# Plain fp32 products for k and q at the start and for f at the end, in an adaLN block on one core

## The edit

k and q of pairs 0 to 3 and f of pairs 28 to 31 become plain fp32 products of the unsplit operands, so ScalarE's and GpSimd's splitting of h for the first four pairs is left out, as is VectorE's subtraction for xd of the last four and the splitting of the last batch's weight. TensorE then waits for h, or for the copy of xd, itself. x of pairs 1 and 2 is loaded ahead of most weights. The orders of the steps in the slots of all four engines are written anew; TensorE's middle slot is nearly the old one begun at another place. The diff is cut to its core; the orders of the other engines, of which only the first lines of VectorE's start slot stand here, are changed in the same way.

```diff
+WHOLE = 4
...
+        xd_t = sb("xd_t", [P, DC, TOK])
...
             sp.dma_start(xin[:, 0], x_pairs[0]).then_inc(x_loaded[0], 16)
+            sp.dma_start(xin[:, 1], x_pairs[1]).then_inc(x_loaded[1], 16)
             for tile, r in ((k_bias, bk), (y_bias, bo)):
                 sp.dma_start(tile[:], r.rearrange("(a d) -> a d", a=1).to_broadcast([P, D])
                              ).then_inc(loaded["tiles"], 16)
             sp.dma_start(bq_t[:], bq.rearrange("(m p) -> p m", p=P), allow_slow_non_contiguous=True
                          ).then_inc(loaded["tiles"], 16)
+            sp.dma_start(xin[:, 2], x_pairs[2]).then_inc(x_loaded[2], 16)
+            sp.dma_start(wmod_sb[:, :, 2 * D:], wmod_v[:, :, 2 * D:]).then_inc(loaded["wmod_rest"], 16)
             sp.dma_start(wf[:], w_ffn.rearrange("(c p) n -> p c n", p=P)).then_inc(loaded["wf"], 16)
-            sp.dma_start(xin[:, 1], x_pairs[1]).then_inc(x_loaded[1], 16)
-            sp.dma_start(wmod_sb[:, :, 2 * D:], wmod_v[:, :, 2 * D:]).then_inc(loaded["wmod_rest"], 16)
-            for p in range(2, RING):
+            for p in range(3, RING):
...
             def h_low(at):
                 p, r = at.p, at.r
-                pool.wait_ge(S["hi_ready"], p + 1)
+                if isinstance(p, int) and p < WHOLE:
+                    return
+                pool.wait_ge(S["hi_ready"], p - WHOLE + 1)
                 g.tensor_tensor(h_lo[:, r % 4], h[:, r % RING], h_hi[:, r % 4].bitcast(F32), ALU.subtract
...
             def gated_weight_low(at):
                 b, bb = at.b, (at.r // PPB) % 2
+                if isinstance(b, int) and b == BATCH - 1:
+                    return
                 pool.wait_ge(S["wg_hi_ready"], b + 1)
...
             def h_high(at):
                 p, r = at.p, at.r
+                if isinstance(p, int) and p < WHOLE:
+                    return
                 act.wait_ge(S["h_ready"], p + 1)
...
                 act.wait_ge(S["xdt_psum"], p + 1)
                 if reused(p, 1):
                     act.wait_ge(S["f_psum"], p)
-                a.activation(xd_hi[:].rearrange("p c t -> p (c t)"), b_tr[:], ACT.Copy
+                whole = isinstance(p, int) and p >= NPAIR - PPB
+                a.activation((xd_t[:] if whole else xd_hi[:]).rearrange("p c t -> p (c t)"), b_tr[:], ACT.Copy
                              ).then_inc(S["xd_hi_ready"], 1)
...
             def project_k(at):
                 p, r = at.p, at.r
                 k = r % 4
-                if not reused(p, 1):
-                    pe.wait_ge(setup["w_lo"], 1)
-                pe.wait_ge(S["lo_ready"], p + 1)
+                whole = isinstance(p, int) and p < WHOLE
+                if whole:
+                    pe.wait_ge(loaded["wk"], 16)
+                    pe.wait_ge(S["h_ready"], p + 1)
+                else:
+                    if isinstance(p, int) and p == WHOLE:
+                        pe.wait_ge(setup["w_lo"], 1)
+                    pe.wait_ge(S["lo_ready"], p - WHOLE + 1)
                 pe.wait_ge(S["k_seeded"], p + 1)
                 for t in range(PAIR):
                     tok = slice(t * P, (t + 1) * P)
+                    if whole:
+                        last = project(b_k[:, t * D:(t + 1) * D],
+                                       [(h[:, r % RING, cc, tok], w_in[:, cc, D:2 * D]) for cc in range(DC)])
+                        continue
...
             def project_q(at):
...
                 for m in range(DC):
                     f = slice(m * P, (m + 1) * P)
+                    if whole:
+                        last = project(b_q[:, m * TOK:(m + 1) * TOK], [(w_in[:, cc, f], h[:, r % RING, cc]) for cc in range(DC)])
+                        continue
...
             def project_f(at):
                 p, r, b = at.p, at.r, at.b
                 kb = (r // PPB) % 2
-                pe.wait_ge(S["xd_lo_ready"], p + 1)
-                pe.wait_ge(S["wg_ready"], b + 1)
+                whole = isinstance(p, int) and p >= NPAIR - PPB
+                if whole:
+                    pe.wait_ge(S["xd_hi_ready"], p + 1)
+                    pe.wait_ge(S["w_gb_ready"], b + 1)
+                else:
+                    pe.wait_ge(S["xd_lo_ready"], p + 1)
+                    pe.wait_ge(S["wg_ready"], b + 1)
                 pe.wait_ge(S["f_seeded"], p + 1)
                 for t in range(PAIR):
                     tok = slice(t * P, (t + 1) * P)
+                    if whole:
+                        last = project(b_f[:, t * D:(t + 1) * D], [(xd_t[:, cc, tok], w_gb[:, cc]) for cc in range(DC)])
+                        continue
...
             def xd_low(at):
                 p = at.p
+                if isinstance(p, int) and p >= NPAIR - PPB:
+                    return
                 dve.wait_ge(S["xd_hi_ready"], p + 1)
...
             def slot(s):
-                s.pair(project_k, 4)
-                s.per_batch(m_product, 9)
-                s.pair(transpose_xd, 12)
-                s.pair(project_y, 9)
                 s.pair(transpose_x, 3)
                 s.pair(accumulate_g, 5)
                 s.pair(project_q, 5)
                 s.per_batch(transpose_g, 8)
                 s.pair(project_f, 12)
                 s.per_batch(kv_product, 8)
+                s.pair(transpose_xd, 11)
+                s.per_batch(m_product, 8)
+                s.pair(project_k, 3)
+                s.pair(project_y, 8)
 
             def start_slot(s):
-                s.per_batch(m_product, 9)
+                s.pair(project_f, 12)
+                s.pair(transpose_x, 3)
+                s.once(open_k, 2)
+                s.pair(transpose_xd, 11)
+                s.once(v_row, 3)
+                s.pair(project_y, 8)
+                s.per_batch(kv_product, 8)
+                s.per_batch(transpose_g, 8)
                 s.pair(project_q, 5)
+                s.pair(accumulate_g, 5)
+                s.once(open_q, 3)
                 s.once(modulation_columns, 0)
-                s.pair(transpose_xd, 12)
-                s.once(open_k, 0)
-                s.per_batch(kv_product, 8)
+                s.per_batch(m_product, 8)
+                s.pair(project_k, 3)
+                s.once(gate_rows, 3)
...
             def end_slot(s):
-                s.pair(transpose_xd, 12)
-                s.per_batch(m_product, 9)
-                s.pair(transpose_x, 3)
-                s.pair(project_y, 9)
-                if s.n > LAST + 3:
-                    keep_clock(8)
-                s.per_batch(kv_product, 8)
-                s.pair(project_q, 5)
                 s.pair(project_f, 12)
                 keep_clock(8)
                 s.per_batch(transpose_g, 8)
-                s.pair(project_k, 4)
+                s.per_batch(m_product, 8)
+                s.pair(project_q, 5)
+                s.per_batch(kv_product, 8)
+                s.pair(project_y, 8)
+                if s.n > LAST + 3:
+                    keep_clock(8)
+                s.pair(transpose_x, 3)
                 s.pair(accumulate_g, 5)
+                s.pair(project_k, 3)
+                s.pair(transpose_xd, 11)
...
             def start_slot(s):
-                s.once(v_row, 2)
+                s.pair(scales, 10)
+                s.pair(elu_k, 3)
+                s.pair(gained, 8)
+                s.pair(xd_low, 11)
+                s.pair(y_stats, 8)
+                s.pair(x_moments, 1)
+                s.pair(k_sums, 3)
+                s.chain(add_eps, 1)
+                s.pair(make_x1, 8)
+                s.pair(inverses, 10)
+                s.once(modulation, 1)
+                s.pair(y_moments, 8)
+                s.chain(refine, 1)
+                s.chain(refine_again, 1)
+                s.pair(block_max, 10)
+                s.chain(roots, 1)
...
```

More of the change, by code:

```diff
@@ L464, in slot @@
             def slot(s):
[L465 to L473, removed]
+                s.pair(dequantised, 8)
+                s.pair(h_low, 0)
+                s.pair(normalised_k, 1)
@@ L475, in start_slot @@
+                s.pair(h2_scaled, 7)
+                s.pair(h2_shifted, 7)
+                s.per_batch(gated_weight, 5)
+                s.pair(x_plus_shift, 4)
+                s.pair(quantised, 7)
+                s.per_batch(gated_weight_low, 8)
             def start_slot(s):
-                s.pair(h2_scaled, 8)
-                s.pair(x_plus_shift, 5)
                 s.once(bias_tiles, 0)
-                s.per_batch(gated_weight_low, 9)
-                s.pair(quantised, 9)
-                s.pair(h_low, 1)
@@ L482, in start_slot @@
[L482 to L485, removed]
-            def first_slot(s):
[L488 to L497, removed]
@@ L521, in _ @@
-            run(pool, start_slot, first_slot, slot, last_slot, end_slot, 9)
+                s.pair(dequantised, 8)
+                s.per_batch(gated_weight_low, 8)
+                s.pair(h_low, 0)
+                s.pair(h2_scaled, 7)
+                s.pair(normalised_k, 1)
+                s.pair(quantised, 7)
```

(250 more changed lines are left out.)

67 lines of the change are left out of this document (15 added, 52 removed).

## The program it belongs to

```python
# x is 8 x 1024 x 256; every weight is 256 x 256
mod = (silu(c) @ wmod).reshape(8, 6, 1, -1)         # sa, ca, ga, sb, cb, gb
h = layernorm(x) * (1 + ca) + sa
q = elu(h @ Wq + bq) + 1                            # 16 heads of 16
k = elu(h @ Wk + bk) + 1
k = k / sqrt(sum(k * k over the head) + eps)
v = h @ Wv + bv
attn = (q @ k.T) @ v                                # no softmax: linear attention
y = h + attn @ Wo + bo
x = x + ga * (layernorm(y) * gamma + beta)
h = layernorm(x) * (1 + cb) + sb
x = x + gb * (mx_quantised(h) @ mx_quantised(weight).T + bias)   # fp6 grid, blocks of 32
```

## The kernel as it stood

| What | Value |
|---|---|
| Time, median of 3 runs | 395.94 us (394.98 to 396.16) |
| The profiled execution | 397.67 us, span 395.9 us |
| PE busy | 358.9 us (91%) |
| DVE, ACT, POOL busy | 314.0, 295.1, 291.7 us |
| PE busy in 120 to 161 us | 40.45 of 41 us |
| PE busy in 20 to 44 us | 19.18 of 24 us |
| PE busy in 360 to 380 us | 16.49 of 20 us |

### Profiler output for the unedited kernel

One profiled execution on the slowest core, in us unless ns is written; L12 is line 12 of the kernel. 1 busy time (PEld: TensorE's weight loads), 2 busy tenths in 40 slices (PEclk: granted clock), 3 DMA queues, 4 the chain that ended last, 5 costly groups with the idle time before them and its releaser, 6 DMA issues.

```text
span 395.9 us, 8096 instructions
## 1 busy us (share of the span) xinstructions
PE 358.9 (91%) x2362; PEld 321.3 (81%) x2362; DVE 314.0 (79%) x1014; ACT 295.1 (75%) x621; POOL 291.7 (74%) x265
## 2 busy tenths in 40 slices
PE   4487779989999999999999999989999998988798
PEld 4156668879999989988999899989998987877576
DVE  2458784886999789987999799979998878688862
ACT  2367866887899889987998799978997875644331
POOL 5232337587799779887988879796988698778872
PEclk9999998999999999999999999999999999999999
DMA  6800020210111311131113111411221000210011
GB/s 197 337 0 3 5 108 26 108 27 1 55 55 53 134 55 55 55 133 57 53 55 132 54 53 53 132 53 42 64 100 61 25 21 18 99 52 31 26 53 56
DMA packets 13026, 26.71 MB, mean 67 GB/s; under 512 B 1680, under 2 KB 3256, under 8 KB 12992
## 3 DMA queue, kind: packets, MB, share of 16 engines
q1 hardware_dynamic: 11776, 25.23, 18.5%
q10 hardware_dynamic: 1088, 1.05, 0.8%
q0 software_dynamic: 128, 0.03, 0.1%
HBM read 17.87 MB, written 8.44 MB: 66 GB/s over the span
## 4 chain that ended last, share of the span: by engine, by line
PE 48%; POOL 18%; DVE 12%; issue 11%; ACT 5%; DMA 3%; SPq 1%; POOLq 1%; DVEq 0%; ACTq 0%
PE b_y L898 11%; PE b_k L898 7%; PE b_g L948 7%; PE b_q L898 6%; PE b_f L898 5%; POOL t L435 4%; POOL late L444 3%; PE b_tr L994 3%; POOL h_lo L393 3%; PE b_tr L921 2%; DMA xin<-in_L_attn_x_dram 2%; POOL late L420 2%; POOL late L427 2%; PE b_g L1034 2%; PE b_g L1046 2%
## 5 line engine op out<-in xcount | busy, mean ns | idle before, releaser
L393 POOL TENSOR_TENSOR h_lo<-h,h_hi 128x512 fp32r<-128x512 f32 x32 | 41.4, 1294 | 49.0 <-ACT h_hi L591 43.5
L948 PE MATMUL b_g<-xn,kn 128*128 128x257 f32 x256 | 60.9, 380 | 0.0
L898 PE MATMUL b_y<-m_sb,q_t 128*128 128x256 f32 x232 | 59.7, 380 | 0.0
L948 PEld LDWEIGHTS b_g<-xn,kn 128*128 128x128 f32 x256 | 46.3, 190 | 5.3
L413 POOL TENSOR_TENSOR late<-xin,bc 128x512 f32<-128x512 f32 x32 | 41.1, 1285 | 11.6 <-DMA bc<-bc_rows 11.6
L898 PE MATMUL b_k<-w_hi,h_hi 128*128 128x256 f32 x128 | 38.1, 298 | 9.4 <-POOL h_lo L393 5.2
L420 POOL TENSOR_TENSOR late<-late,bc 128x512 f32<-128x512 f32 x32 | 41.2, 1287 | 6.5 <-ACT late L551 6.5
L551 ACT ACTIVATE late<-late,shift,rstd 128x256 f32<-128x256 f32 x64 | 35.0, 594 | 11.6 <-DVE shift L1252 11.1
L898 PE MATMUL b_q<-h_hi,w_hi 128*128 128x256 f32 x128 | 42.2, 329 | 0.0
L898 PEld LDWEIGHTS b_y<-m_sb,q_t 128*128 128x128 f32 x232 | 39.6, 191 | 3.0
L427 POOL TENSOR_TENSOR late<-late,bc 128x512 f32<-128x512 f32 x32 | 41.0, 1283 | 0.6
(11 more groups left out here) (166 smaller groups left out, 1103.0 us busy)
## 6 DMA issues: line engine op xcount, KB each, us to landing
xin<-in_L_attn_x_dram SPq DMA_DIRECT2D x32, 256.0 KB, 2.8
out_dram<-late SPq DMA_DIRECT2D x32, 256.0 KB, 2.0
bc<-bc_rows SPq DMA_DIRECT2D x8, 768.0 KB, 4.3
late<-in_L_wmod_dram SPq DMA_DIRECT2D x1, 1024.0 KB, 11.3
late<-in_L_wmod_dram SPq DMA_DIRECT2D x1, 512.0 KB, 4.7
w_in<-in_L_attn_Wk_dram ACTq DMA_DIRECT2D x1, 256.0 KB, 2.8
w_in<-in_L_attn_Wq_dram ACTq DMA_DIRECT2D x1, 256.0 KB, 5.0
w_in<-in_L_attn_Wv_dram ACTq DMA_DIRECT2D x1, 256.0 KB, 8.5
```

Source lines behind the costliest of these rows:

```text
L393: g.tensor_tensor(h_lo[:, r % 4], h[:, r % RING], h_hi[:, r % 4].bitcast(F32), ALU.subtract).then_inc(S["lo_ready"], 1)
L898: return mm(dst, lhs, rhs, start=False, stop=last, is_transpose=is_transpose, skip_group_check=True)
L948: last = mm(b_g[m][:, 0:D + 1], kn[:, r % 2, t, m * P:(m + 1) * P], xn[:, r % 4, t], start=(r % PPB == 0 and t == 0), stop=(r % PPB == PPB ...
```

## A guess before measuring

TensorE was taken to bound the middle, and chains of short steps over all engines the fill and drain. From 395.9 us, 8 us (of 10 in the fill) and 3.5 us (drain) came off: 384.5 us, range 377 to 391 us.

## On the chip

The edit cost 2.3% of the run time.

The changed kernel takes 405.12 us (median of four runs, 404.28 to 405.76) against 396.05 us before: a ratio of 1.023, 95% interval 1.0205 to 1.0255. The forecast was 384.5 us. The profiled execution took 404.28 us, with a span of 402.4 us against 395.9 us.

A forecast was written before the change was run, and what follows sets the result against it.

The forecast's parts named there:

- The step on the drain: Drain: without xd_lo for four pairs and with the transposes of xd behind y, 3.5 us less.
- The saving of the plain f: Drain, very end: the dropped xd_lo saves 0.69 us less the 0.3 us that plain f costs.
- the first term: Fill: x1 loaded early, its statistics behind the roots, frees the first chain of roots about 4 us earlier.
- the second: Fill: without the split of h, net about 1.5 us less a pair, 6 us over four pairs.
- The middle: Middle: TensorE is busy 40.45 of 41 us, its work and nearly its order unchanged, so no change expected.
- The way to the other side: Setup work delays first y by the fill's gain; middle loses 1 us in seven batches: 399 us; slower, chance 0.05.

## Review

### Why the prediction was wrong

The forecast was 384.5 us, from 8 us less in the fill and 3.5 us less in the drain. The kernel took 405.1 us against 396.05 us.

**The main cause is the place of one step in VectorE's end slot.** The last linear layer f needs the low part of its operand xd, which VectorE makes by a subtraction. Before, this subtraction was the first step of the end slot; the change put it behind the statistics and moments of a later pair's y, the block maximum and the inverses. TensorE's end slot now has f ahead of the next y. The two orders close a loop, low part, f, filling matmuls, y, statistics, next low part, of 10.65 us a pair where the drain had gone at 7.4 us. With the subtraction alone moved back to the front the kernel took 399.29 us in place of 405.12 us, and the drain, from the result of pair 24 to that of pair 31, 48.03 in place of 54.65 us (46.79 us before the change). The Trainium skill, PSUM — Partial Sum Buffer, section Engine vs sequencer instructions, says that the other engines' queues are strictly first in, first out and that matmuls start in program order; the trace agrees: y's operands wait behind f, and low parts behind statistics.

**Much of the loop's extra length is the clock.** While f waited, TensorE stood idle for 3.84 us and its granted clock fell to 0.50. There f took 2.93 us and the filling matmuls 2.95 us, against 1.70 and 1.85 us in the kernel with the subtraction first, whose round is 7.56 us. That is 2.33 of the 3.09 us by which the rounds differ. So the loop at full clock would be about 8.3 us, an estimate from these figures; no run shows it apart.

**The step on the drain failed.** The prediction counted 3.5 us less there. It worked out only 0.4 us of it, the subtraction of 0.69 us less the 0.3 us that plain f costs; for the rest it said that y would be taken off the wait for GpSimd's quantising, as the transposes of xd now stand behind y. That looked at one move on one engine. Before, the transposes ahead of y waited 1.13 us for GpSimd. In the changed kernel y stands behind f, f behind the low part, and the low part behind a block maximum that, when the loop began, waited for GpSimd until 354.55 us: y was still held by GpSimd, by a longer way, and f, ahead of it, waited 3.84 us. The drain took 7.86 us more and not 3.5 us less. With TensorE's transposes put back ahead of y alone, the kernel still took 403.64 us. VectorE's end slot, which the excerpt of the diff leaves out, was not followed step by step.

**A second cost was overlooked at the very end.** In the last three slots two groups of eight filling matmuls now stand together between f of one pair and the transposes of the next. The last xd was ready at 391.60 us and its transposes began at 394.55 us. Without the second group the kernel took 402.04 us, 3.1 us less. This and the main cause overlap with the other order changes, so the gains of single moves do not add up: with the low part and the transposes both moved back it took 399.24 us.

**The saving of the plain f is small at best.** It was counted as 0.69 less 0.3 us at the end, and as relief for VectorE. With f split again and the new orders kept, the kernel took 405.86 us against 405.12 us, which is within the spread of the executions. In the changed kernel the seed of f (the value that its sum starts from) stands behind the copy of xd on ScalarE, and f waits 1.27 us for both: from the last transposes to f it is 1.87 us against 2.36 us before, so 0.49 us came back in place of 0.69 us.

**In the fill the first term was right, the second too large.** The early load of the second pair of x, with its statistics behind the first roots, brought the first normalised x from 15.32 to 10.90 us, 4.4 us, where 4 us was forecast. The split of h was counted as 6 us over four pairs. With k and q of these pairs split again the kernel took 407.37 us, so the plain products won about 2.2 us; the first result came at 98.39 us, against 96.15 to 97.69 us in the six traces without the split. By the trace the next h stands behind the square of k, and that behind a VectorE that has setup work of the weights in between, which would explain why the distance did not shorten by the whole length of the split. With the split in both, the pairs came every 8.0 us instead of 7.0 us; how much of this is the new orders and how much the granted clock, which fell to 0.66 and 0.63 in that trace, stays open. The first result came 3.85 us earlier instead of 8.

**The middle was not untouched.** The forecast put nothing there, since TensorE's order is nearly the old one. From the result of pair 4 to that of pair 24 the changed kernel needs 207.33 us against 205.55 us, and all six variants with these orders need 2 to 4 us more than before. This is one trace of each kernel; which order costs it stays open.

**The way to the other side was named with the wrong mechanism.** The prediction gave 399 us for it, from setup work that holds back the first y and from 7 us more in the middle. The fill stayed ahead, the middle lost 1.8 us, and the drain, which was not named, did the rest. A chance of 0.05 for slower was far too small for a change that rewrites every slot of four engines.

### What to carry to other kernels

When a diff reorders steps on several engines, close the loops across them: for each step moved back, find who waits for it, what stands behind the waiter on its own engine, and whether that feeds what the step now stands behind. Do it for the fill and the drain by themselves, as slack that hides such a loop in a full pipeline is gone there. Look also at what an idle TensorE does to its own clock on such a loop. Filling matmuls belong in a gap that a wait leaves, and not ahead of transposes whose input is ready: here sixteen of them held back the last transposes by 2.95 us.

### What the runs showed of the hardware that I had not expected

TensorE's idle 3.84 us in the drain cost more than themselves: the granted clock was 0.50 from 356 to 360 us, and twelve fp32r products took 2.93 us there against 1.70 us at full clock in the kernel with the low part first. The Trainium skill, TensorE: Matmul & The Clock Gate, section What's actually happening, has an idle array at 1.2 GHz and a busy one at 2.4 GHz; the 0.50 agrees.

In the traces of the kernels with the new orders, whose code in the middle is the same, one batch takes either 41.4 us (four traces) or 43.1 us (three). Each kernel has one trace, and the executions of one kernel alone spread over as much (397.60 to 400.06 us with both moves), so it is not shown whether the kernel or the execution decides. In the same way the fill, with the same code, ended at 96.15 to 97.69 us. A difference of 1.7 us between two traces of this kernel need therefore not come from the edit's own work.
